# An LSTM with a modulated residual: the recurrent weights loaded in two parts in place of four

**Profile.** One profiled execution on the slowest core, in us unless ns is written; L12 is line 12 of the kernel. 1 busy time (PEld: TensorE's weight loads), 2 busy tenths in 40 slices (PEclk: granted clock), 3 DMA queues, 4 the chain that ended last, 5 costly groups with the idle time before them and its releaser, 6 DMA issues.

```text
span 477.9 us, 31908 instructions
## 1 busy us (share of the span) xinstructions
PE 460.6 (96%) x13131; PEld 420.0 (88%) x13144; DVE 382.1 (80%) x2796; ACT 270.6 (57%) x2122; POOL 7.3 (2%) x19
## 2 busy tenths in 40 slices
PE   8999999999999999999999999999999999999986
PEld 5988989889898898989889898998989889898885
DVE  6788788887787887788887787887788887787886
ACT  3656565565655656565565655656565565655553
POOL 6000000000000000000000000000000000000000
PEclk9999999999999999999999999999999999999999
DMA  7000010000000001010000001001010000000000
GB/s 232 15 5 5 3 27 5 15 16 4 26 5 26 4 5 27 3 27 4 14 16 4 26 5 27 3 5 27 3 27 4 16 15 4 15 5 16 3 5 25
DMA packets 5954, 8.62 MB, mean 18 GB/s; under 512 B 656, under 2 KB 5040, under 8 KB 5808
## 3 DMA queue, kind: packets, MB, share of 16 engines
q1 hardware_dynamic: 5600, 6.42, 4.6%
q10 hardware_dynamic: 208, 0.15, 0.1%
HBM read 4.48 MB, written 2.10 MB: 14 GB/s over the span
## 4 chain that ended last, share of the span: by engine, by line
PE 89%; DVE 4%; ACT 4%; issue 1%; DMA 1%; SPq 0%; DVEq 0%
PE ig_ps L892 33%; PE fo_ps L892 20%; PE ig_ps L792 10%; PE f_ps L892 7%; PE ig_ps L897 5%; PE fo_ps L792 4%; PE side_ps L810 3%; PE f_ps L792 2%; DVE H_hi L531 2%; ACT scan_in L350 1%; PE f_ps L897 1%; PE fo_ps L897 1%; DMA wh_sb<-in_L_cond_Wh_dram 1%; ACT so L354 1%; PE ig_ps L804 1%
## 5 line engine op out<-in xcount | busy, mean ns | idle before, releaser
L892 PE MATMUL ig_ps<-H_hi,wh_hi 128*128 128x32 f16 x2550 | 243.6, 180 | 0.0
L892 PE MATMUL ig_ps<-H_hi,wh_lo 128*128 128x32 f16 x2550 | 242.8, 180 | 0.0
L892 PE MATMUL fo_ps<-H_hi,wh_hi 128*128 128x32 f16 x1020 | 158.3, 186 | 10.9 <-DVE H_hi L531 7.7
L892 PEld LDWEIGHTS ig_ps<-H_hi,wh_hi 128*128 128x128 f16 x2550 | 166.6, 96 | 0.0
L892 PEld LDWEIGHTS ig_ps<-H_hi,wh_lo 128*128 128x128 f16 x2550 | 155.5, 96 | 0.0
L892 PE MATMUL fo_ps<-H_hi,wh_lo 128*128 128x32 f16 x1020 | 151.7, 180 | 0.0
L892 PE MATMUL ig_ps<-H_lo,wh_hi 128*128 128x32 f16 x1275 | 147.6, 176 | 0.0
L346 ACT ACTIVATE forget<-fo_ps 128x8 f32<-128x8 f32 x255 | 45.3, 178 | 174.1 <-PE fo_ps L897 174.1
L897 PE MATMUL ig_ps<-H_lo,wh_hi 128*128 128x8 f16 x1275 | 140.8, 167 | 0.0
L892 PEld LDWEIGHTS fo_ps<-H_hi,wh_hi 128*128 128x128 f16 x1020 | 84.4, 95 | 47.4 <-DVE H_hi L531 40.9
L350 ACT ACTIVATE scan_in<-ig_ps 128x16 f32<-128x16 f32 x510 | 99.7, 195 | 18.2
(11 more groups left out here) (150 smaller groups left out, 1185.3 us busy)
## 6 DMA issues: line engine op xcount, KB each, us to landing
out_dram<-o_sb SPq DMA_DIRECT2D x16, 128.0 KB, 2.3
x_in<-in_x_dram SPq DMA_DIRECT2D x15, 128.0 KB, 2.7
wh_sb<-in_L_cond_Wh_dram SPq DMA_DIRECT2D x4, 256.0 KB, 4.2
wx_sb<-in_L_cond_Wx_dram SPq DMA_DIRECT2D x2, 512.0 KB, 7.1
w_sb<-in_L_cond_weight_dram SPq DMA_DIRECT2D x1, 256.0 KB, 7.5
x_in<-in_x_dram ACTq DMA_DIRECT2D x1, 128.0 KB, 5.5
bias_rows<-in_L_cond_b_dram ACTq DMA_DIRECT2D x3, 4.0 KB
cond_sb<-in_cond_dram ACTq DMA_DIRECT2D x1, 8.0 KB
```

The lines of the kernel that those rows point to most:

```text
L892: return nc.tensor.matmul(to[:, window, :], w[:, k, cols], part[k][:, s % WIN], start=False, stop=True, skip_group_check=True)
```

**Timings so far.**

- median of 3 runs: 479.79 us (479.72 to 480.76)
- the profiled execution: its time, its span: 479.69 us, 477.9 us
- TensorE busy: 460.6 us, 96% of the span
- VectorE busy: 382.1 us, 80%
- ScalarE busy: 270.6 us, 57%
- granted TensorE clock: 0.999
- Wh: 4 transfers of 256 KB, median from issue to landing: 4.2 us
- Wx: 2 transfers of 512 KB: 7.1 us
- first x block (issued by ScalarE), 128 KB: 5.5 us

**Computes.**

```python
# x: (8, 256, 256), cond: (8, 256), Wx, Wh: (256, 1024), b: (1024,), weight: (256, 256)
def lstm(x, h0, Wx, Wh, b):                  # c0 = 0
    xW = einsum('ntd,dk->ntk', x, Wx) + b
    def step(h, c, xw_t):
        a = xw_t + h @ Wh
        i, f, o = sigmoid(a[:, :H]), sigmoid(a[:, H:2*H]), sigmoid(a[:, 2*H:3*H])
        g = tanh(a[:, 3*H:])
        c = f * c + i * g
        return o * tanh(c), c
    # over all 256 values of t, one after the other
x = x + lstm(x, cond, Wx, Wh, b)
ys = cond / 16                               # 1 / sqrt(256)
d = rsqrt(einsum('bi,io->bo', ys * ys, weight * weight) + 1e-8)
out = x + einsum('bsi,io->bso', x * ys[:, None, :], weight) * d[:, None, :]
```

**Modification.** Each row block of Wh is loaded by one transfer of whole rows (512 KB, 1024 fp32 values to a partition) in place of two with half of the columns each. Each block has one semaphore, VectorE takes one maximum over its 1024 columns in place of two over 512, and both maxima stand behind the small operations on cond, where one of the four stood ahead of them. Two more empty instructions are placed at the end of VectorE's step 0.

```diff
-FILL = {0: 3, 10: 3, ...
+FILL = {0: 5, 10: 3, ...
...
-        chunk_max = sb("chunk_max", [P, 2 * KC])
+        chunk_max = sb("chunk_max", [P, KC])
...
-        wh_loaded = [[sem(f"wh_loaded{k}{part}") for part in range(2)] for k in range(KC)]
+        wh_loaded = [sem(f"wh_loaded{k}") for k in range(KC)]
...
             for k in range(KC):
-                for part in range(2):
-                    cols = slice(part * G4 // 2, (part + 1) * G4 // 2)
-                    sp.dma_start(wh_sb[:, k, cols], Wh[k * P:(k + 1) * P, cols]).then_inc(wh_loaded[k][part], 16)
+                sp.dma_start(wh_sb[:, k, :], Wh[k * P:(k + 1) * P, :]).then_inc(wh_loaded[k], 16)
...
-            def widest(k, part):
-                at, cols = k * 2 + part, slice(part * G4 // 2, (part + 1) * G4 // 2)
-                dve.wait_ge(wh_loaded[k][part], 16)
-                nc.vector.tensor_reduce(chunk_max[:, at:at + 1], wh_sb[:, k, cols], AX.X, ALU.max,
-                                        apply_absolute_value=True).then_inc(chunk_max_ready, 1)
-
-            widest(0, 0)
             dve.wait_ge(condT_ready, 1)
...
-            for k, part in ((0, 1), (1, 0), (1, 1)):
-                widest(k, part)
-            dve.wait_ge(chunk_max_ready, 2 * KC)
+            for k in range(KC):
+                dve.wait_ge(wh_loaded[k], 16)
+                nc.vector.tensor_reduce(chunk_max[:, k:k + 1], wh_sb[:, k, :], AX.X, ALU.max,
+                                        apply_absolute_value=True).then_inc(chunk_max_ready, 1)
+            dve.wait_ge(chunk_max_ready, KC)
...
-            for part in range(2):
-                pe.wait_ge(wh_loaded[0][part], 16)
+            pe.wait_ge(wh_loaded[0], 16)
             for h in HALVES:
                 for gate in (I, G, O):
                     from_h0(h, gate, 0)
-            for part in range(2):
-                pe.wait_ge(wh_loaded[1][part], 16)
+            pe.wait_ge(wh_loaded[1], 16)
```

More of the change, by code:

```diff
@@ L23 @@
 WARM_UPS = (7, 1, 1)
-FILL = {0: 3, 10: 3, 19: 7, 29: 13, 39: 8, 49: 8, 59: 9, 69: 8, 79: 13, 89: 6, 99: 5, 109: 13, 119: 8, 129: 7, 139: 9, 149: 8, 159: 13, 169: 6, 179: 5, 189: 13, 199: 8, 209: 7, 219: 9, 229: 8, 239: 13, 249: 10}
+FILL = {0: 5, 10: 3, 19: 7, 29: 13, 39: 8, 49: 8, 59: 9, 69: 8, 79: 13, 89: 6, 99: 5, 109: 13, 119: 8, 129: 7, 139: 9, 149: 8, 159: 13, 169: 6, 179: 5, 189: 13, 199: 8, 209: 7, 219: 9, 229: 8, 239: 13, 249: 10}
 def lstm_modulated_residual(
```

**Outcome.** Run time stayed within half a per cent, up by 0.23%.

The changed kernel takes 480.56 us, the median of 22 executions, beside 479.78 us of the kernel before in 22. The ratio is 1.0023 (95% interval 1.0014 to 1.0033): slower by about 1.1 us by the ratio (0.7 to 1.6 by its interval), and by 0.8 us between the two medians. The profiled execution took 484.43 us (span 482.6 us, mean clock 0.985) and is the slowest of the 22; the next slowest took 482.17 us. A second profile of the same kernel, in the first experiment, is nearer to the median.

The account below looks back on a forecast made before the run. The prediction took the start to be bounded by Wh's last landing and the maximum behind it. It summed 0.23 us for the wider maximum and -0.4 for earlier landing to about -0.2 of 479.79: 479.6 us, range 479.0 to 480.6 (8 in 10).

Parts of the forecast that it names:

- bounded by the landing of Wh and the maximum behind it: First 16 us: the waits run from Wh's fourth part, landing at 7.75 us, through the turned row maximum to the first step.
- The maximum over 1024 columns: VectorE, behind the last Wh landing: the wide maximum should take 1.22 us, where 512 elements take 0.69.
- cost with an unchanged landing: Row maximum at the start: 0.53 us more for the wider maximum, less about 0.30 us spare, about 0.23 us.
- Wh was to land 0.4 us earlier: Wh load: fewer SyncE issues and packets twice as long take about 0.4 us off the 5.62 us transfer.
- the cap on the gain: TensorE at the start: x's first block must be turned before the row maximum, so little over 0.5 us can be won.
- The way to the other side: Wx, issued about 0.9 us earlier, delays Wh's second half some 0.8 us, making 480.8 us; slower by over 0.2% given 0.11.
- A small gain: Whole kernel: about -0.2 us of 479.79, to 479.6 us; within 0.2% given 0.82, faster by over 0.2% 0.07.

Follow-up runs that it names:

- the first experiment: The changed kernel run again unaltered, for a second profile, beside the kernel before: 480.60 us (5 executions) beside 479.11, ratio 1.0039; its profiled execution took 480.09 us.

**Why the prediction was wrong.**

The main cause of the loss is the first x block, which lands late. Wh now takes SyncE two issues fewer, so SyncE has all of Wx (1 MB) issued by 2.6 us in place of 3.8. The x block, which ScalarE issues at 2.41 us in both kernels, then has most of its packets moved behind most of Wx. It landed at 9.4 and 10.1 us in two profiles in place of 7.9, and TensorE, whose program turns it ahead of the row maximum, waited 1.08 and 2.74 us for it. With Wx issued only after that block, and nothing else of the change undone, the kernel took 478.33 us beside 479.42 of the kernel before (ratio 0.9974, 0.9965 to 0.9983). With the change in full but the x block issued 1 us earlier, ahead of the bias, it took 479.18 us beside 479.11.

- The start was said to be bounded by the landing of Wh and the maximum behind it. That is true of the kernel before, where TensorE waited 0.94 us for Wh and none for x. In the changed kernel it no longer held: the bound passed to the x block.
- The maximum over 1024 columns was put at 1.22 us, and took 1.22. Its cost with an unchanged landing was put at 0.23 us. With only the maxima changed the first recurrent product began 0.20 us later; the ratio of 1.0013 (1.0003 to 1.0023) is 0.1 to 1.1 us and too wide to size it. By the start this term was right, but in the whole change it lay off the path.
- Wh was to land 0.4 us earlier. It landed 1.3 us earlier in one profile of the changed kernel, at 6.4 in place of 7.75, and 1.9 us earlier in the other, so this term was too small by a factor of three or more. In the first, 0.9 of the 1.3 us is the earlier issue of the last part (1.19 us in place of 2.13), which was not added up, and 0.4 the shorter transfer. Nothing was gained by it, since TensorE waited for x.
- The step that failed is the cap on the gain: it was limited by "x's first block, issued at 2.41 us and landing 5.5 us later", and that 5.5 us was carried over as a constant, so that a later landing of x had no term in the sum. It is not a constant. It was 7.0 and 7.7 us after the change, 7.2 us in the kernel before once Wx had been issued ahead of it, and 4.1 us with whole rows and Wx behind it. The 5.5 us depended on the work queued ahead of the block, and the change moved that work.
- The way to the other side that was named had the right origin, Wx issued about 0.9 us earlier, and the wrong victim. It was to delay the second half of Wh and make 480.8 us; Wh came earlier, and the x block, issued behind Wx from the other engine, paid. That its figure is near the measured one is luck.
- A small gain was predicted, 479.6 us, and a loss was measured, 480.56, which is beyond the noise of 22 executions. That 480.56 still lies in the stated range (479.0 to 480.6), by 0.04 us, says nothing for the argument: the range held the loss, but the sum had no step that gave it.

The Trainium skill, "DMA: Bandwidth & Descriptors", section "Issuing engines are not separate DMA queues", states that transfers issued from different engines run on the same 16 DMA engines. The traces agree: a block issued by ScalarE landed 4.1 to 7.7 us after its issue, according to what SyncE had issued before it. The same page of the Trainium skill, section "Queues, rings and completion order", states that each DMA engine takes turns between the queues that have work. By that rule the x block would not have to wait for SyncE's whole backlog, if its packets were ready at the engines; the traces do not show when they were. Here it nearly did wait: half of its packets had started when SyncE's queue had moved 1.77 MB of the 2.0 MB issued ahead, and 1.00 MB of 1.0 MB in the kernel with Wx behind it. For these traces the order of issue is the better guide, with one exception. With the change in full but Wx held back to 2.59 us, only 1.0 MB was begun ahead of the block, and yet 1.36 MB had moved and the block landed after 7.3 us. Its issue (2.40 to 3.06 us) overlapped with the issues of both parts of Wx. In the kernel before, with half rows of Wh, it overlapped with the first part only and landed after 5.5 us. Whether the overlap with the second part or the whole rows next to it cost those 1.8 us is not shown.

The clock made the loss larger in at least one execution, the slowest of the 22 (484.43 us). There TensorE had stood idle for 2.74 us; the clock was 0.50 (1.2 GHz) from about 11.1 to 17.9 us, and the first recurrent product began 4.3 us late. In the other profile (480.09 us), with 1.08 us of idle, it stayed at 1.0 from the wait on and the product was 0.9 us late. With the x block issued 1 us later in the kernel before, TensorE was idle for 3.10 us. The profiled execution turned the block 2.0 us late and lost 2.8 us more at the lower clock, and all four executions lay between 484.2 and 485.1 us. How much of the loss by the ratio, 1.1 us, is clock was not separated; the profile nearest to the median shows none of it between the wait and the first product.

Not settled: in the profile of the kernel before a block of 16 steps takes 28.67 us, in those of the changed kernel 28.60 and 28.63. But the kernel before with only its x block late shows 28.67, as does, in the same job, the changed kernel with its whole rows in four transfers, and the kernel before with only its maxima changed shows 28.60 in another job. So this goes with the job rather than with the change, and no part of the result is put down to it.

**What to carry to other kernels.**

When a change makes issues fewer or larger, list what is issued from every queue in time order, and ask which small transfer now stands behind which large one; its "time to landing" holds the backlog ahead of it and is not a property of the transfer alone (here 4.1 to 7.7 us for one block). Before a faster load is credited, follow the consumer's program order to the next thing it waits for. If a small block is needed early, issue it ahead of the bulk, or hold the bulk back until it is issued: here 1.8 us of delay to Wx turned a loss of 0.23% into a gain of 0.26%.

**What was not expected of the hardware.**

- A transfer on ScalarE's queue waited for nearly everything that SyncE had issued before it (1.77 of 2.0 MB, 1.00 of 1.0 MB), almost as if both were one line; with Wx issued during its own issue it waited for more (1.36 MB, with 1.0 MB begun before it).
- Issuing the x block 1.0 us later made it land 2.7 us later, and made the kernel 4.8 us slower by the medians.
- Transfers of 64 rows of 4 KB took 0.6 us each to issue, beside 0.4 for 128 rows, and during them the engines moved 215 to 242 GB/s, beside 299 to 347 in the same windows of the kernel before.
